# Cross-attention and FFN block: FFN stages re-tiled on TensorE, attention scores in two row tiles, part buffers by tile, new instruction orders

**Trace summary.** One profiled execution on the slowest core, in us unless ns is written; L12 is line 12 of the kernel. 1 busy time (PEld: TensorE's weight loads), 2 busy tenths in 40 slices (PEclk: granted clock), 3 DMA queues, 4 the chain that ended last, 5 costly groups with the idle time before them and its releaser, 6 DMA issues.

```text
span 908.9 us, 16991 instructions
## 1 busy us (share of the span) xinstructions
PE 774.3 (85%) x5714; PEld 375.4 (41%) x5714; DVE 631.5 (69%) x1134; ACT 536.7 (59%) x833; POOL 622.0 (68%) x627
## 2 busy tenths in 40 slices
PE   5856789898989897998989896989989898988646
PEld 4423344353535343443535352544435353534121
DVE  2236668686868787687878686786878686878422
ACT  2345356757584857567574847566675757565513
POOL 7026486869586977669695868768696969686820
PEclk9979979899989999899999898998999899999978
DMA  8524474786769594876778685768668585645621
GB/s 323 145 48 81 92 125 86 128 176 115 169 119 187 105 186 84 154 168 128 151 118 172 135 182 78 167 131 155 148 129 175 106 174 106 104 117 93 142 49 76
DMA packets 329175, 121.03 MB, mean 133 GB/s; under 512 B 316783, under 2 KB 317447, under 8 KB 329083
## 3 DMA queue, kind: packets, MB, share of 16 engines
q1 hardware_dynamic: 328507, 119.22, 64.6%
q10 hardware_dynamic: 576, 0.64, 0.2%
HBM read 22.77 MB, written 16.78 MB: 44 GB/s over the span
## 4 chain that ended last, share of the span: by engine, by line
PE 71%; DVE 6%; issue 6%; DMA 5%; ACT 5%; POOL 4%; SPq 1%; ACTq 0%; POOLq 0%; DVEq 0%
PE tr_banks L1606 18%; PE mm_banks L1606 18%; PE lg_banks L1643 9%; PE mm_banks L1707 7%; PE mm_banks L1661 7%; PE lg_banks L1640 3%; PE tr_banks L1698 3%; PE mm_banks L1717 3%; ACT inner L977 2%; DMA xT<-x_parts 2%; DMA pT<-p_parts 2%; PE mm_banks L1598 2%; DMA probs<-in_mask_1x1xSxS_ik 1%; POOL p_parts L732 1%; DVE stats L1323 1%
## 5 line engine op out<-in xcount | busy, mean ns | idle before, releaser
L732 POOL TENSOR_TENSOR p_parts<-probs,p_parts 128x616 f16<-128x616 f32 x128 | 171.9, 1356 | 44.6 <-ACT p_parts L957 44.4
L1606 PE MATMUL tr_banks<-xT,wqT 128*128 128x512 f16 x768 | 181.1, 388 | 10.4 <-DMA xT<-x_parts 8.3
L1606 PE MATMUL mm_banks<-woT,aT 128*128 128x512 f16 x768 | 170.9, 379 | 7.2 <-issue 4.7
L726 POOL TENSOR_TENSOR probs<-probs,row_inv 128x616 f32<-128x616 f32 x128 | 153.9, 1217 | 5.0
L1643 PE MATMUL lg_banks<-k_blocks,qT 128*128 128x308 f16 x768 | 145.2, 304 | 0.0
L1287 DVE TENSOR_REDUCE row_max<-lg_banks 128x8 f32<-128x616 f32 x128 | 101.2, 791 | 47.1 <-PE lg_banks L1643 46.3
L957 ACT ACTIVATE p_parts<-probs 128x616 f16<-128x616 f32 x128 | 90.4, 709 | 50.2 <-POOL probs L726 44.1
L1606 PEld LDWEIGHTS tr_banks<-xT,wqT 128*128 128x128 f16 x768 | 74.0, 99 | 110.4 <-issue 32.3
L1291 DVE TENSOR_TENSOR probs<-lg_banks,row_max 128x616 f32<-128x616 f32 x128 | 102.4, 800 | 20.9 <-POOL p_parts L732 7.4
L949 ACT ACTIVATE probs<-probs 128x616 f32<-128x616 f32 x128 | 90.6, 711 | 43.6 <-DVE probs L1291 43.4
L1301 DVE TENSOR_REDUCE row_sum<-probs 128x8 f32<-128x616 f32 x128 | 96.5, 786 | 27.6 <-ACT probs L949 22.5
(11 more groups left out here) (92 smaller groups left out, 997.8 us busy)
## 6 DMA issues: line engine op xcount, KB each, us to landing
xr<-in_x SPq DMA_DIRECT2D x32, 512.0 KB, 5.2
out_x<-xr SPq DMA_DIRECT2D x32, 512.0 KB, 3.2
v_now<-v_blocks SPq DMA_DIRECT2D x6, 384.0 KB, 2.9
pT<-p_parts SPq DMA_TRANSPOSE x128, 3.6
k_blocks<-kT_all SPq DMA_DIRECT2D x32, 38.5 KB, 3.9
pT<-in_L_xattn_Wk SPq DMA_DIRECT2D x1, 1024.0 KB, 9.1
wq_raw<-in_L_xattn_Wq SPq DMA_DIRECT2D x1, 1024.0 KB, 13.2
qT<-in_L_xattn_Wv SPq DMA_DIRECT2D x1, 1024.0 KB, 15.1
```

The source lines that it names most:

```text
L726: pool.tensor_tensor(block_of(k), block_of(k), inv, ALU.mult).then_inc(probs_ready, 1)
L732: pool.tensor_tensor(p_parts[:, k % PS, 1, 0:2 * LW], probs[:, k % 4, :], p_parts[:, k % PS, 0, 0:2 * LW], ALU.subtract).then_inc(p_lowere ...
L1606: last = pe.matmul(bank, stationary(a, c), moving(b, c), start=(n == 0), stop=(n == len(passes) - 1))
```

**Old kernel.**

| | before |
|---|---|
| time, median of 3 runs | 910.9 us (909.92 to 912.0) |
| time of the profiled execution | 910.64 us |
| span of the profiled execution | 908.9 us |
| granted TensorE clock, mean | 0.929 of full speed |
| TensorE matmul busy | 774.3 us (85%) |
| TensorE weight load busy | 375.4 us (41%) |
| VectorE busy | 631.5 us (69%) |
| ScalarE busy | 536.7 us (59%) |
| GpSimd busy | 622.0 us (68%) |
| chain that ended last | PE 71%, DVE 6%, issue 6%, DMA 5%, ACT 5%, POOL 4% |

**Computes.**

```
def xattn(q_src, ctx, mask, Wq, Wk, Wv, Wo):
    q, k, v = q_src @ Wq.T, ctx @ Wk.T, ctx @ Wv.T          # split into 16 heads of 32
    logits = einsum('bhqd,bhkd->bhqk', q, k) / sqrt(32)
    logits = where(mask == 0, -1e9, logits)                 # mask 1 x 1 x 2048 x 77
    a = einsum('bhqk,bhkd->bhqd', softmax(logits), v)
    return a.reshape(b, -1, 512) @ Wo.T

def ffn(x, Win, bin_, W1, b1, W2, b2, Wout, bout):          # M = 64, INNER = 16
    s = einsum('btd,dm->btm', x, Win) + bin_
    h = relu(s[..., None] * W1 + b1)                        # 64 units, 16 inner values each
    g = einsum('btmh,mh->btm', h, W2) + b2
    return einsum('btm,md->btd', g, Wout) + bout

x = x + xattn(layernorm(x), ctx, ctx, mask, Wq, Wk, Wv, Wo)
x = x + ffn(layernorm(x), Win, bin_, W1, b1, W2, b2, Wout, bout)
```

**Change tried.** Five things change.

- s is made twice, on partitions 0 to 63 and 64 to 127, by a doubled Win in three passes; each ScalarE relu reads it straight from the bank, with one inner index per half of the partitions. The matmuls with `spread`, `s_part` and `s_low` go. W2 is eight blocks of diagonals with 64 columns, and the eight matmuls go to two column halves of one bank. Eight buffers hold the relus. Wout is not stacked any more: each out tile takes three passes over 128 partitions, not two.
- The scores use four key blocks of two heads on 64 partitions each: per half, mask bias for two banks as before, then 12 matmuls of 154 columns that take 64 partitions, in place of 6 of 308 columns that take 128. Key blocks are stored by 8 DMAs, not 4, and the order of the heads in the softmax changes with them (`HEAD_AT`).
- q has a bank of its own and the FFN has one (`q_bank`, `ffn_bank`); before, q and the spread blocks shared two in a ring.
- The parts of x and h have four buffers, not two.
- The written orders of all engines are new, as are parts of the setup.

```diff
+HEAD_AT = [HC * (place // 2 % 2) + 2 * (place // HC) + (place + place // 2) % 2 for place in range(2 * HC)]
+
+
 def cuts():
 
 
     for n in range(PB):
-        for h in range(2 * HC):
-            first, last = max(KEYS * h, P * n), min(KEYS * (h + 1), P * (n + 1))
+        for place in range(2 * HC):
+            first, last = max(KEYS * place, P * n), min(KEYS * (place + 1), P * (n + 1))
             if first < last:
-                yield n, h, first - KEYS * h, first - P * n, last - first
+                yield n, HEAD_AT[place], first - KEYS * place, first - P * n, last - first
 
 
 CUTS = list(cuts())
-HEAD_CUTS = [c for n, c in enumerate(CUTS) if c[1] not in [d[1] for d in CUTS[:n]]]
-TAIL_CUTS = [c for c in CUTS if c not in HEAD_CUTS]
+HEAD_CUTS = sorted((c for n, c in enumerate(CUTS) if c[1] not in [d[1] for d in CUTS[:n]]), key=lambda c: c[1])
+TAIL_CUTS = sorted((c for c in CUTS if c not in HEAD_CUTS), key=lambda c: c[1])
...
-        win = sb("win", [P, 2, C, M], F16)
+        win = sb("win", [P, 2, C, 2, M], F16)
         kT_all = sb("kT_all", [P, B, 2, C, KEYS], F16)
 
-        k_blocks = sb("k_blocks", [P, 2, 2, C, LW], F16)
+        k_blocks = sb("k_blocks", [P, 2, 2, C, 2 * KEYS], F16)
         v_blocks = sb("v_blocks", [P, B - 1, len(CUTS), 4 * DK], F16)
         v_now = sb("v_now", [P, 2, len(CUTS), 4 * DK], F16)
         wq_raw = sb("wq_raw", [P, C, D], F32)
         mask_bias = sb("mask_bias", [P, PER_BATCH, T, KEYS], BF16)
         ident16 = sb("ident16", [P, P], BF16)
-        spread = sb("spread", [P, J, P], F16)
         inner_cols = sb("inner_cols", [P, 3, J], F32)
         w1_div = sb("w1_div", [P, J], F32)
-        units = sb("units", [P, MJ], F32)
-        w2_blocks = sb("w2_blocks", [P, J, DK], F32)
-        bin_col = sb("bin_col", [M, 1], F32)
-        bin16 = sb("bin16", [M, 1], F32)
+        inner_bias = sb("inner_bias", [P, J], F32)
+        units = sb("units", [P, M], F32)
+        w2_blocks = sb("w2_blocks", [P, J, M], F32)
+        bin_col = sb("bin_col", [P, 1], F32)
         b2_col = sb("b2_col", [P, 1], F32)
-        wout = sb("wout", [P, D], F16)
+        wout = sb("wout", [P, 2, D], F16)
...
-        h_space = sb("h_space", [P, 2, 2 * D], F32)
-        x_parts = sb("x_parts", [P, 2, 2, D], F16)
+        h_space = sb("h_space", [P, 3, 2 * D], F32)
+        x_parts = sb("x_parts", [P, T, 2, D], F16)
         xT = sb("xT", [P, T, 2, C, P], F16)
...
-        s_parts = sb("s_parts", [P, ROWS], F16)
-        inner = sb("inner", [P, IN_SLOTS, ROWS], F32)
+        inner_low = sb("inner_low", [P, J // 2, ROWS], F32)
         gT = sb("gT", [P, 2, ROWS], F16)
...
+        inner = [inner_low[:, j, :] for j in range(J // 2)] + [wq_raw[:, j, :] for j in range(J // 2)]
+        q_bank, ffn_bank = tr_banks[:, 0, :], tr_banks[:, 1, :]
...
             def keys(buffer, batch):
 
                 for j in range(HC):
                     rows = slice(DK * j, DK * (j + 1))
-                    sp.dma_start(
-                        k_blocks[rows, buffer, :, :, KEYS * j:KEYS * (j + 1)].rearrange("p a c k -> p (a c) k"),
-                        kT_all[rows, bass.ds(batch, 1), :, :, :].rearrange("p b a c k -> p (b a c) k"))\
-                        .then_inc(k_ready[buffer], 16)
+                    for odd in range(2):
+                        place = (j + odd) % 2
+                        sp.dma_start(
+                            k_blocks[rows, buffer, :, odd:C:2, KEYS * place:KEYS * (place + 1)],
+                            kT_all[rows, batch, :, odd:C:2, :]).then_inc(k_ready[buffer], 16)
...
             def x_part(step, t):
                 g = step.group(2)
-                if t >= 2:
-                    act.wait_ge(x_turned[t - 2], 16 * (g.n + 1))
-                elif not step.first(-2):
-                    act.wait_ge(x_turned[t + 2], 16 * g.n)
+                if not step.first(-2):
+                    act.wait_ge(x_turned[t], 16 * g.n)
                 act.wait_ge(x_norm, T * g.n + t + 1)
-                act.activation(x_parts[:, t % 2, 0, :], x_normed[:, t % 2, :], ACT.Copy).then_inc(x_high, 1)
+                act.activation(x_parts[:, t, 0, :], x_normed[:, t % 2, :], ACT.Copy).then_inc(x_high, 1)
...
-            def s_part(step):
-                mm.wait_ready(act, step, "s", 0)
-                act.activation(s_parts[0:M, :], mm.bank(step, "s", 0)[0:M, :], ACT.Identity, bias=bin16[:, 0:1])\
-                    .then_inc(s_high, 1)
-
-            def relus(step, *chunks):
-                for j in chunks:
-                    tr.wait_ready(act, step, "pre", j)
-                    if j >= IN_SLOTS:
-                        act.wait_ge(g_taken, step.group(-2).n + 1)
-                    elif FFN in step.parts:
-                        mm.wait_ready(act, step, "g", 0)
-                    tr.read(act.activation(inner[:, j % IN_SLOTS, :], tr.bank(step, "pre", j), ACT.Relu,
-                                           bias=inner_cols[:, 1, j:j + 1], scale=w1_div[:, j:j + 1]), step, "pre", j)
+            def relus(step, j):
+                g = step.group(-1 if j < EARLY else -2)
+                if j == 0:
+                    act.wait_ge(s_ready, g.n + 1)
+                act.activation(inner[j], ffn_bank, ACT.Relu, bias=inner_bias[:, j:j + 1], scale=w1_div[:, j:j + 1])\
+                    .then_inc(relu_done, 1)
 
             def g_copy(step):
-                mm.wait_ready(act, step, "g", 0)
-                act.activation(gT[:, 0, :], mm.bank(step, "g", 0), ACT.Identity, bias=b2_col[:, 0:1])\
-                    .then_inc(g_high, 1)
+                act.wait_ge(g_ready, step.group(-2).n + 1)
+                act.activation(gT[:, 0, :], ffn_bank, ACT.Identity, bias=b2_col[:, 0:1]).then_inc(g_high, 1)
...
             # ACT, loop_step (new): its first and last entries
+            def loop_step(step):
+                ahead, front, soft, back, ffn = (AHEAD in step.parts, FRONT in step.parts, SOFT in step.parts, BACK in step.parts, FFN in step.parts)
+                if ffn:
+                    relus(step, 4)
+                    relus(step, 5)
+                if back:
+                    p_part(step, -4)
+                if ffn:
+                    relus(step, 6)
+                    relus(step, 7)
+                if back:
+                    p_part(step, -3)
+                if soft:
+                    exps(step, 0)
+                    exps(step, 1)
+                if back:
+                    p_part(step, -2)
+                if ffn:
+                    g_copy(step)
+                if back:
+                    p_part(step, -1)
+                if front:
+                    q_part(step, 0)
+                if soft:
...
+                    x_part(step, 0)
+                    x_normal(step, 1)
+                    x_part(step, 1)
+                    x_normal(step, 2)
+                    x_part(step, 2)
+                if soft:
+                    exps(step, 7)
+                if front:
+                    q_part(step, 3)
+                if ahead:
+                    x_normal(step, 3)
+                    x_part(step, 3)
+                if back:
+                    relus(step, 0)
+                    relus(step, 1)
+                if soft:
+                    h_normal(step, 0)
+                    h_normal(step, 1)
+                    h_part(step, 0)
+                    h_part(step, 1)
+                if back:
+                    relus(step, 2)
+                    relus(step, 3)
...
-            def s_low(step):
-                n = step.group(-1).n
-                low = s_parts[M:2 * M, :]
-                dve.wait_ge(s_high, n + 1)
-                dve.scalar_tensor_tensor(low, mm.bank(step, "s", 0)[0:M, :], bin16[:, 0:1], s_parts[0:M, :],
-                                         ALU.add, ALU.subtract).then_inc(s_rest, 1)
-                dve.wait_ge(s_rest, n + 1)
-                mm.read(dve.tensor_tensor(low, mm.bank(step, "s", 0)[M:2 * M, :], low, ALU.add), step, "s", 0)
-
             def g_low(step):
                 dve.wait_ge(g_high, step.group(-2).n + 1)
-                mm.read(dve.scalar_tensor_tensor(gT[:, 1, :], mm.bank(step, "g", 0), b2_col[:, 0:1], gT[:, 0, :],
-                                                 ALU.add, ALU.subtract), step, "g", 0)
+                dve.scalar_tensor_tensor(gT[:, 1, :], ffn_bank, b2_col[:, 0:1], gT[:, 0, :], ALU.add, ALU.subtract)\
+                    .then_inc(g_read, 1)
...
-                tr.wait_free(pe, step, "q", o)
-                three_passes(tr.bank(step, "q", o), lambda a, c: wqT[:, a, c, P * o:P * (o + 1)],
-                             lambda b, c: xT[:, :, b, c, :], C).then_inc(tr_ready, 1)
+                            tr.wait_read(pe, SETUP, "woT", c)
+                if not (step.first(-1) and o == 0):
+                    pe.wait_ge(q_read, C * step.group(1).n + o)
+                three_passes(q_bank, lambda a, c: wqT[:, a, c, P * o:P * (o + 1)],
```

(177 more changed lines are left out.)

507 lines of the change are left out of this document (184 added, 323 removed).

**Estimate beforehand.** TensorE was taken to bound the loop; -2.8 us of its work and 0.3 us of waits taken back gave about -3 us in each of 15 steps, -45 us, so 866 us, with 838 to 906 as the range.

**After the run.** Change in run time: -1.3%.

The changed kernel takes 898.7 us (median of 4 runs, 896.32 to 900.17) against 910.6 us (again the median of 4, 909.92 to 912.0): the ratio is 0.9865, with 0.984 to 0.9889 as its 95% interval. That is 12 us of gain, where 45 were forecast. The time lies inside the range of 838 to 906 us, but the gain is about a quarter of the forecast.

The account below looks back on a forecast made before the run.

Parts of the forecast that it names:

- waits ahead of the spread matmuls: On TensorE, 3.4 us a step ahead of the spread matmuls; they do not simply go, and 0.3 us is taken back.
- the relus as the price of the new order: Eight relus must be done ahead of the W2 product, with only two score halves and one q chunk to cover them.
- TensorE bounds it: In the loop, TensorE is busy 180.8 of 200 us, VectorE 153.7 and GpSimd 150.8, so TensorE sets the time.
- VectorE and GpSimd would eat part of a further gain: At about 38 us a step, both then stand closer to the period and take part of any further gain.
- The sum of TensorE's work: Changes to TensorE's matmuls in one step of the loop, together -2.8 us of work.
- The scores were taken at half: Keys' part of the scores, 6.2 us a step for 16 banks, halved if two row tiles run together: -3.1 us.
- The W2 product was taken at no change: W2 product in the FFN: eight matmuls at two column tiles cost about the same in all, 0 us.
- The spread matmuls (-1.7): The eight spread matmuls of a step go, at 0.43 us for two: -1.7 us.
- s (1.42 to 2.59 us, +1.2): Making s: twelve matmuls in pairs of column halves, 1.5 us a step, become twelve of full width, 2.6 us: +1.1.
- the third pass (+0.9): The third pass of the output is four more matmuls a step: +0.9 us.
- The worst case: 64-partition matmuls do not overlap, TensorE waits about 1 us for relus; step +1.3 us, 930 us; slower given 0.17.

**Why the prediction was wrong.**

**The main cause.** The prediction turned TensorE's saved work into time one for one. It did not come out so, because the chain of waits is off TensorE for a part of each step, longer after the change than before, and the new order put much of the shortened work there. In a step of the kernel before, the chain leaves TensorE once, for 7.2 of 49.0 us; in a step of the changed kernel it leaves it twice, for 8.6 and 6.0 of 48.0 us. Five of the eight halves of scores, s and the output tiles now run in these two stretches, beside the chain; before, it was one half and s. So in twelve steps of the loop TensorE is busy 24.4 us less, it is idle 14.0 us more, and the steps are only 10.4 us shorter. The gain of the whole kernel was 12 us, not 45. Two runs bear this out. With 0.8 us a step taken off the output tiles (two passes instead of three) the kernel took 898.1 us against 898.7, and the waits for VectorE's shifted scores in their stretch grew by what had been saved, from 0.45 to 1.31 us a step. With two buffers for the parts instead of four, twelve steps take the same 610.2 us whether the scores are tiled or not, although TensorE's busy time differs by 17.8 us.

**The step that failed: the waits.** The forecast of -3 us a step was 2.8 us less work and 0.3 us less waiting: of the 3.4 us of waits ahead of the spread matmuls, 3.1 were taken to stay. Measured are 2.03 us less of TensorE's busy time and 1.16 us more of its idle time, so -0.87 us a step. The waits ahead of the spread matmuls did go, 52.3 us over the span. But in the new order the first q chunk comes ahead of the W2 product and waits for the transpose of the last x tile, 62.2 us over the span against 8.3 before, typically 4.4 us a step. That tile's low part stands behind the power for h in GpSimd's order, and the power waits for the residual of the output projection of the same step, so the stretch runs from that projection over VectorE and GpSimd and a 3.1 us transpose, 8.6 us in all. The prediction looked at the relus as the price of the new order and not at where x would come from; the last relu ended 1.2 us ahead of the W2 product and held nothing up in the loop.

**What bounds the loop.** The prediction read from TensorE's 180.8 of 200 busy us that TensorE bounds it. A busy share does not tell whether the busy time is on the chain. With the score tiles alone put into the kernel before, TensorE was busy 20.6 us less in twelve steps and they were 7.5 us shorter, about a third of it. In one step of that run the chain was off TensorE for another 12.9 us, over the sums, divisions and parts of the probabilities and a transpose of 4.4 us. So paths through the other engines were almost as long as TensorE's already. The prediction said that VectorE and GpSimd would eat part of a further gain; they ate most of the first one.

**The sum of TensorE's work.** It was -2.8 us a step and the pieces give -2.7, but by two errors that cancel. The scores were taken at half, -3.1 us; half a tile went from 1.06 to 0.88 us, -1.4 us a step. Twelve matmuls of 154 columns on 64 partitions take 0.51 us, where six of 308 took 0.78 and full overlap would give 0.39, and the mask's two matmuls ahead of them take 0.37 us where they took 0.28. The Trainium skill, "TensorEngine Tiling (Array Packing)", section "Theoretical Speedup", gives row tiles up to twice the speed; here the keys' part went 1.5 times as fast. The Trainium skill, on the same page under "Key Properties", says that a change of the tiling mode drains the engine; the extra 0.09 us at the mask's matmuls, which stand between two modes, agrees with that but does not prove it. The W2 product was taken at no change; with 64-column tiles in one go it takes 3.58 us, where its two halves took 2.86 and 2.38, -1.7 us, of which 0.5 us is the lower clock of the first half. The spread matmuls (-1.7), s (1.42 to 2.59 us, +1.2) and the third pass (+0.9) were about right. These pieces leave out the clock at the first q chunk and how the single spread matmuls ran between waits, which would explain that the busy time fell by 2.0 us a step and not by 2.7.

**The clock.** It was not in the sum. After the wait the first q chunk runs at a granted clock of 0.61 to 0.67 and takes 4.71 us on average against 2.76 for the others, 1.95 us a step. With 16 extra matmuls in the wait, whose results are not used, it took 2.75 us, so the idle time does it. The Trainium skill, "TensorE: Matmul & The Clock Gate", Part 1, says that the low rate is the default state and that activity lifts it; the trace agrees, 0.61 behind 4.2 us without a matmul and 1.00 when they are filled. This cost is only in part new. The kernel before ran the first half of its W2 product and two spread matmuls at 0.50, with the product's half at 2.86 us against 2.38 and the two spread matmuls at 0.80 us against 0.43, 0.85 us in all; the mean clock over the twelve steps was 0.94 before and 0.95 after. Nor is the clock what held back the gain: filling the wait made six of twelve steps 1.36 us shorter, but others waited up to 2.5 us for the transposes of the probabilities or stood 3.0 and 3.2 us at the jump back of the loop, and that kernel took 903.3 us.

**Where the gain came from.** The score tiles alone, in the kernel before, gave 10.6 us (900.7 us); the whole change gives 12. The parts do not add up, though: with two buffers the same tiles gave nothing. No run has the FFN part, the new orders and the four buffers without the score tiles, so what they are worth without the tiles is not measured. They rest on the four buffers: with two, the changed kernel took 945.2 us, and ScalarE waited 59.0 us over the span for transposes of x. 7.2 of the 10.4 us gained in the loop come from the two steps with the loop's jump back, 53.0 and 53.6 us before and 50.1 and 49.3 after, whose stall now falls in large part into a wait that is there anyway. Ten plain steps gained 0.33 us each.

**The worst case.** The rival named for a slower kernel, 64-partition matmuls without overlap and a wait of 1 us for the relus, did not happen; the matmuls overlapped in part.

**What stays open.** Which single link sets the period, if one does. Taking 4.1 us of GpSimd's work off a step (bout added to 8 columns) gave 0.44 us there and 892.5 us in all; shortening the low part of the last x tile and half of the relus together gave 0.57 us and 887.1 us, and the chain then went over GpSimd's adds of bout. No run did both, and none shortened the second stretch, from the W2 product over VectorE's order to the next scores.

**What to carry to other kernels.**

An engine that is 90% busy need not set the time. Look up in the chain of waits where it leaves this engine and where it comes back, and count only the work that a change takes off outside these stretches: here 0.8 us less a step inside one of them only made a wait longer. Even on the chain, work taken off pays only until the next path is as long. When an order is changed, follow the first instruction that it puts ahead back to its data, through the order of each engine that makes them, and price the work behind the new wait at the clock that such work was granted: here twelve matmuls took 4.71 us behind it and 2.76 elsewhere. A change of several parts can lean on one of them: with two buffers in place of four the changed kernel lost 46.5 us and was slower than the kernel before.

**What the runs showed of the hardware.**

- Twelve matmuls of 64 partitions by 154 columns, alternating between two row tiles, take 0.51 us, 43 ns each; 308 columns on 128 partitions take 0.13 us each.
- An f32 product with 64 output columns in two alternating column tiles takes 3.58 us for eight matmuls of 512 columns; with 32 output columns in four tiles it took 2.38 us for four, both at full clock. At a granted clock of 0.50 those four took 2.86 us, 1.2 times as long, where two f16 matmuls of 512 columns took 0.80 us against 0.43.
- Behind a wait of 4.4 us twelve f16 matmuls took 4.40 us at a mean granted clock of 0.61; with 16 unused matmuls in the wait they took 2.75 us at 1.00.
- At the jump back of the loop TensorE stalled for 3.4 and 3.6 us in the kernel before. In the kernel with the filled wait it stalled twice each time, 3.0 and 3.2 us, then 1.4 and 2.7 us. After the change 1.34 and 1.37 us are seen, and these two steps are 50.1 and 49.3 us long beside 49.0 for the others.
